# Layer 1 of a two-layer graph network: loaded relation rows pass through two PSUM banks on their way to the edge products

### Which function is being tuned?

```python
h_src = h_hc[src]
r_uv = r_hc[edge_type]
m = clifford_linear(h_src * r_uv, msg_w, msg_b)
gate = sigmoid(r_uv.reshape(r_uv.shape[0], -1) @ gate_w.T + gate_b)
m = m * gate[:, :, None]
norm = maximum(deg_src[src] * deg_dst[dst], 1.0) ** (-0.5)
m = m * norm[:, None, None]
h_agg = segment_sum(m, dst, num_segments=num_nodes)
h_out = clifford_linear(h_hc + h_agg, upd_w, upd_b)
```

### Which lines change?

ScalarE copies each loaded tile of relation rows (257 of its columns) from SBUF to one of two PSUM banks that layer 1 had left unused, in turn. VectorE's one product over three tiles becomes three products, one per tile, each with the gathered rows from SBUF and the relation rows from a bank. Two new semaphores order this: a copy waits for the load and for the product that last read its bank, and a product waits for its copy. ScalarE makes the first two copies of a group before it copies the gather indices, which wait for the group's gather, and the third after it. TensorE's matmul of a loaded tile waits for that tile's product, where it waited for the one over all three.

```diff
--- before.py
+++ after.py
@@ -202,6 +202,8 @@
         type_bank_forward, type_bank_backward = bank[5], bank[6][:, W1:W1 + P]
         row_bank_forward, row_bank_backward = (bank[6], bank[7]), (bank[6],)
         iota_bank = bank[7][:, 0:P]
+        early_bank = [bank[5], bank[6]]
+        assert EARLY == (3, 3) and BY_PE == (1, 1)
         types_bf = onehot[0]
         type_bank = bank[SUM_BANKS]
         row_bank = [[bank[SUM_BANKS + 1 + BY_PE[0] * q + t] for t in range(BY_PE[q])] for q in range(2)]
@@ -378,6 +380,8 @@
         iota_kept = sem("iota_kept")
         tile_product_ready = sem("tile_product_ready")
         product_ready = sem("product_ready")
+        early_in_bank = sem("early_in_bank")
+        early_product_ready = sem("early_product_ready")
         summed1 = sem("summed1")
         acc1_added = sem("acc1_added")
         staged_ready = sem("staged_ready")
@@ -873,17 +877,31 @@
                     act.wait_ge(rows_gathered[q], i * GATHERED)
                 act.copy(gather_idx[q][:, :], rec_col(i, q, 1)).then_inc(idx1_ready, 1)
 
+            def early_to_bank(i, q, s):
+                act.wait_ge(early_rows_in[q], i * 16 + 16)
+                act.wait_ge(early_product_ready, i * sum(EARLY) + (q * EARLY[0] + s + 1))
+                act.copy(early_bank[(q * EARLY[0] + s) % 2][:, 0:C + 1], rg[q][:, s * W1:s * W1 + C + 1]
+                         ).then_inc(early_in_bank, 1)
+
             type_columns(0, 0, True)
             indices1(0, 0, True)
             type_columns(0, 1, True)
             copy_types(0, 1, True)
             indices1(0, 1, True)
+            act.wait_ge(nodes_ready, NB + BN)
+            act.sem_inc(early_product_ready, 2)
             with act.Fori(1, PAIRS) as i:
                 for q in range(2):
                     type_columns(i, q, False)
                     copy_types(1 - q, i * 2 + q, False)
+                    early_to_bank(i - 1, q, 0)
+                    early_to_bank(i - 1, q, 1)
                     indices1(i, q, False)
+                    early_to_bank(i - 1, q, 2)
             copy_types(1, G, False)
+            for q in range(2):
+                for s in range(EARLY[q]):
+                    early_to_bank(PAIRS - 1, q, s)
 
 
             def stage(b, p):
@@ -1341,11 +1359,12 @@
             def products(i, q):
                 n = i * 2 + (q + 1)
                 dve.wait_ge(rows_gathered[q], i * GATHERED + GATHERED)
-                dve.wait_ge(early_rows_in[q], i * 16 + 16)
                 dve.wait_ge(summed1, n * UNROLL)
-                dma_rows = slice(0, EARLY[q] * W1)
-                dve.tensor_tensor(product[q][:, dma_rows], hg[q][:, dma_rows], rg[q][:, dma_rows],
-                                  ALU.mult).then_inc(tile_product_ready, 1)
+                for s in range(EARLY[q]):
+                    here = slice(s * W1, s * W1 + C + 1)
+                    dve.wait_ge(early_in_bank, i * sum(EARLY) + (q * EARLY[0] + s + 1))
+                    dve.tensor_tensor(product[q][:, here], hg[q][:, here], early_bank[(q * EARLY[0] + s) % 2][:, 0:C + 1],
+                                      ALU.mult).then_inc(early_product_ready, 1)
                 for t in range(BY_PE[q]):
                     here = slice((EARLY[q] + t) * W1, (EARLY[q] + t) * W1 + C + 1)
                     dve.wait_ge(rel_rows_ready, i * sum(BY_PE) + (q * BY_PE[0] + t + 1))
@@ -1718,7 +1737,7 @@
                     pe.wait_ge(onehot1_ready, n)
                     for s in range(UNROLL):
                         if s < UNROLL - 1:
-                            pe.wait_ge(tile_product_ready, i * sum(BY_PE) + (q * BY_PE[0] + 1 + max(0, s - EARLY[q] + 1)))
+                            pe.wait_ge(early_product_ready, i * sum(EARLY) + (q * EARLY[0] + s + 3))
                         else:
                             pe.wait_ge(product_ready, n + 2)
                         pe.wait_ge(acc1_added, n * UNROLL + (s - SUM_BANKS + 1))
```

### What does the profiler show before the change?

One profiled execution on the slowest core, in us unless ns is written; L12 is line 12 of the kernel. 1 busy time (PEld: TensorE's weight loads), 2 busy tenths in 40 slices (PEclk: granted clock), 3 DMA queues, 4 the chain that ended last, 5 costly groups with the idle time before them and its releaser, 6 DMA issues.

```text
span 3747.4 us, 98070 instructions
## 1 busy us (share of the span) xinstructions
PE 2974.9 (79%) x23260; PEld 2522.7 (67%) x23261; DVE 2681.1 (72%) x8884; ACT 1426.5 (38%) x5320; POOL 2570.3 (69%) x2670
## 2 busy tenths in 40 slices
PE   6999999999998677778777777667667776766765
PEld 3988888888888566666666666555555555555554
DVE  6766666666665566666666666778788788888868
ACT  2665655665666444444444444321111111111113
POOL 2777777777777777777777777047777777777750
PEclk8999999999999899999999999889999999999988
DMA  4333333333332455555555556346666666666662
GB/s 120 106 105 107 105 104 105 105 107 104 104 106 103 127 143 145 142 143 142 144 142 145 142 140 132 65 128 184 171 177 180 173 176 181 175 174 183 176 124 69
DMA packets 375748, 506.42 MB, mean 135 GB/s; under 512 B 186609, under 2 KB 234297, under 8 KB 375597
## 3 DMA queue, kind: packets, MB, share of 16 engines
q0 software_dynamic: 98736, 234.36, 24.3%
q1 hardware_dynamic: 207465, 178.27, 17.0%
q10 hardware_dynamic: 69520, 93.50, 7.2%
HBM read 345.52 MB, written 160.33 MB: 135 GB/s over the span
## 4 chain that ended last, share of the span: by engine, by line
issue 28%; POOL 19%; DVE 17%; SPq 16%; DMA 12%; PE 4%; DVEq 4%; POOLq 0%; ACT 0%; ACTq 0%
POOL ring L604 16%; SPq L455 9%; SPq L406 6%; DMA records<-edge_records 5%; DVE acc L1361 5%; DMA ring<-scaled_nodes,gather_idx 4%; DVE onehot_w L1329 3%; DVE ring L1336 3%; POOL rows_by_source L589 2%; DVEq L406 2%; DVE product L1352 2%; PE bank L1725 2%; DVE product L1347 1%; PE bank L1679 1%; DMA rows_by_source<-ring,scatter_idx 1%
## 5 line engine op out<-in xcount | busy, mean ns | idle before, releaser
L623 POOL DMA_INDIRECT ring<-scaled_nodes,gather_idx x880 | 852.2, 968 | 423.8 <-issue 411.8
L589 POOL DMA_INDIRECT rows_by_source<-ring,scatter_idx x880 | 862.5, 980 | 300.5 <-issue 222.3
L1552 PE MATMUL bank<-rel_parts,acc 125*128 125x258 bf16 x7920 | 960.8, 274 | 101.3 <-DVE acc L1114 100.1
L604 POOL DMA_INDIRECT ring<-in_x_dram,gather_idx x880 | 834.9, 949 | 296.6 <-issue 283.3
L1552 PEld LDWEIGHTS bank<-rel_parts,acc 125*128 125x128 bf16 x7920 | 756.2, 98 | 246.6 <-DVE acc L1114 141.2
L1725 PE MATMUL bank<-product,onehot_w 128*128 128x257 f32 x1760 | 495.3, 405 | 358.4 <-DVE product L1347 350.8
L1725 PEld LDWEIGHTS bank<-product,onehot_w 128*128 128x128 f32 x1760 | 310.0, 196 | 452.7 <-issue 422.4
L1361 DVE TENSOR_TENSOR acc<-acc,bank 128x257 f32 x880 | 372.1, 423 | 109.6 <-PE bank L1725 29.3
L1198 DVE TENSOR_TENSOR acc<-acc,bank 128x129 f32 x880 | 255.1, 290 | 262.7 <-PE bank L1615 173.5
L874 ACT CAST gather_idx<-records 128x4 int32 (+1 forms) x220 | 43.3, 197 | 1008.7 <-DMA ring<-scaled_nodes,gather_idx 1008.7
L1708 PE MATMUL bank<-rel_parts,ring 125*128 125x257 bf16 x2640 | 375.5, 278 | 0.2 <-DVE ring L1336 0.2
(11 more groups left out here) (207 smaller groups left out, 4195.2 us busy)
## 6 DMA issues: line engine op xcount, KB each, us to landing
ring<-early_relation_rows SPq DMA_DIRECT2D x220, 387.0 KB, 3.8
ring<-rows_by_source SPq DMA_DIRECT2D x220, 325.0 KB
early_relation_rows<-product ACTq DMA_DIRECT2D x220, 258.0 KB
early_relation_rows<-product ACTq DMA_DIRECT2D x220, 129.0 KB
records<-edge_records SPq DMA_DIRECT2D x880, 2.0 KB
rows_by_source<-ring,scatter_idx POOLq DMA_INDIRECT x880
ring<-in_x_dram,gather_idx POOLq DMA_INDIRECT x880
ring<-scaled_nodes,gather_idx POOLq DMA_INDIRECT x880
```

The source lines that it names most:

```text
L589: pool.indirect_dma_start(row_dram, bass.IndirectOffsetOnAxis(ap=scatter_idx[m][:, s:s + 1], axis=0), out_rows[m][:, s * W0:(s + 1) * W0], ...
L604: pool.indirect_dma_start(xg[q][:, s * H:(s + 1) * H], None, x_halves, bass.IndirectOffsetOnAxis(ap=gather_idx[q][:, s:s + 1], axis=0)).th ...
L623: pool.indirect_dma_start(hg[q][:, s * W1:(s + 1) * W1], None, h_dram, bass.IndirectOffsetOnAxis(ap=gather_idx[q][:, s:s + 1], axis=0)).th ...
L1552: mm = pe.matmul(banks[t][:, 0:W1], early_onehot[q][:, c0:c0 + P], rel_part[part][:, k * W1:(k + 1) * W1], start=(part == 0 and k == 0), s ...
```

### How long did it take before?

| | |
|---|---|
| time, median of 3 (lowest to highest) | 3755.49 us (3752.39 to 3759.91) |
| the profiled execution's own time, its span | 3749.41 us, 3747.4 us |
| busy share of the span: TensorE, VectorE, ScalarE, GpSimd | 79%, 72%, 38%, 69% |
| chain that ended last, shares: issue, GpSimd, VectorE, SyncE's queue, DMA | 28%, 19%, 17%, 16%, 12% |
| from 2500 to 3560 us, inside layer 1's edge loop: VectorE, GpSimd gathers, ScalarE busy | 916.5, 786.8, 133.6 us of 1060 |

### Faster or slower?

New time over old: 1.0021, so close to no change.

The changed kernel takes 3762.03 us (median of 20 runs, 3758.91 to 3765.78) against 3754.41 us before (median of 20, 3747.94 to 3761.48): a ratio of 1.0021, 95% interval 1.0014 to 1.0028. The profiled execution took 3762.51 us with a span of 3759.6 us, 12.2 us above the span before.

A forecast was written before the change was run, and what follows sets the result against it. VectorE and GpSimd run almost level in layer 1's edge loop; VectorE's added 114 us, less 65 to 75 us absorbed by its gather waits, leaves about 45 us: 3755 + 45 = 3800 us, range 3768 to 3835 us.

The forecast's parts named there:

- add 0.52 us to VectorE's work: Layer 1's edge loop: the fourth product ends at 1.82 us instead of 1.30 us, so VectorE gets 0.52 us more per group.
- the earlier sums don't help: Layer 1's edge loop: TensorE's earlier sums save nothing, since VectorE adds them only after its one-hots, which move back too.
- The hand-overs: Between VectorE's products and ScalarE's third copy: 0.13 us each, two of them before the third product starts at 1.06 us.
- The copy itself: ScalarE's copy into a bank before the third product: 0.38 us, taken from its copy of 258 columns.
- The wait that was to absorb: VectorE's waits for gathers, 85.9 us in 203 groups: 65 to 75 us of the added time was to vanish there.
- the forecast of 45 us: Whole kernel: about 45 us of VectorE's added time remain, which GpSimd then spends waiting for products.
- 114 and some 70 us: VectorE over 220 groups: 114 us added by the products, of which its waits for gathers absorb 65 to 75 us.
- hardly ever held GpSimd up: GpSimd before the change: gathers issued with 0.34 us between them, so it hardly ever waits for a buffer.
- The way to the other side: Three-tile product's two SBUF reads had slowed GpSimd's gathers and copies hide better: about 3740 us; chance of faster 0.11.

### Why the prediction failed: VectorE got back what its products lost

**The main cause.** The change was to add 0.52 us to VectorE's work on each group of four tiles. It added next to nothing: 0.02 us in a pair of like groups (4.87 to 4.89 us), 0.05 us in the mean of all groups (5.23 to 5.28 us, waits included). The four products do take longer, 1.62 us in place of 1.30 us, but TensorE now starts a group's sums 0.56 us after the products begin, where it started them after 1.25 us, and VectorE's additions come 0.34 us sooner. With TensorE's sums held back until all three loaded products were done, and nothing else altered, they start after 1.42 us, and the kernel took 3819.26 us in place of 3762.03 us. In the changed kernel the earlier sums are thus worth 57 us, and without them the change would have cost 1.7% in place of 0.2%. They are worth that only where VectorE has the longer way: with one product per tile, all read from SBUF and without copies, the sums start as early, yet the kernel takes 3754.65 us, as much as before the change, since VectorE then waits longer for the gathers (0.73 us of idle time before a group's first product, 0.51 us before the change).

**The step that failed.** The prediction held that the earlier sums don't help, "since VectorE adds them only after its one-hots". That is right as to order and wrong as to what ended last. In the kernel before, the additions started 0.12 us after the end of the one-hot types (3009.80 to 3009.92) and 0.05 us after the one-hot destinations; after the change both start 0.08 to 0.09 us before the instruction ahead of them ends. So the additions had waited for the sums, twice per group. Most of these gaps are too short for the profile to name what ended them, but there are 220 groups. Without this help the time, 3819 us, would have lain inside the forecast's range, so this step carried the miss; two wrong sizes, which follow, pulled against each other.

**The hand-overs.** The prediction took 0.13 us for each hand-over between VectorE and ScalarE, from the gap between two dependent additions. Those are two instructions of one engine. From the end of the first product (3007.28, by its 0.42 us) to the copy (3007.32), and from the copy's end (3007.70) to the third product (3007.73), it took 0.04 and 0.03 us. The third product starts 0.87 us after the first, not 1.06 us; the product block grew by 0.32 us, not by 0.52 us, which is 44 us less over 220 groups. The copy itself, 0.375 us, was right.

**The wait that was to absorb.** Of VectorE's 85.9 us of waits for gathers, 65 to 75 us were to disappear, since only "part" was register loads. Nearly all of it was. VectorE stood idle for 0.19 or 0.67 us before the products of most groups of the kernel before, whether or not the profile named a gather, and between 2500 and 3600 us only some 17 us of 106.4 us lay above that. With the sums held back, where VectorE had the longest way of all these kernels, still 98.4 us were left in the same stretch. So over 220 groups at most some 18 us could be absorbed, and the forecast of 45 us was the difference of two terms, 114 and some 70 us, that were both too large.

**What the change still costs.** A gather may start only when the product that last read its buffer is done, and it starts 0.80 us after that. In the kernel before, this hardly ever held GpSimd up, as the prediction said: 5 gathers of 841. After the change 106 of 834 start so, since the products end later, and later gathers bring VectorE's next rows later. When GpSimd could start its first two gathers after the first two products, the kernel took 3739.97 us, and the median pair of groups 10.21 us in place of 10.40 us; 0.19 us over 110 pairs is 21 us, against 22 us measured. When the third product read SBUF and waited for no copy, and so released the buffers 0.20 us sooner, the kernel took 3747.65 us.

**The way to the other side.** The prediction named it: the three-tile product's two reads from SBUF slow GpSimd's gathers, and the copies hide better than thought, so that the time falls to about 3740 us. The first part was so, the fall was not. One gather in eight before was stretched, 16.9 us in all between 2500 and 3600 us; with every product reading a bank it is 0.8 us. With the products split but all read from SBUF the gathers are stretched by 20.7 us and the kernel takes 3754.65 us, as much as before the change; with only the third tile's rows read from SBUF it is 9.2 us and 3747.65 us. The Trainium skill, "SBUF — State Buffer", section "Who interferes with whom", says that a VectorE instruction with two SBUF inputs contends with a GpSimd instruction that reads SBUF. The trace agrees: the stretched gathers end 0.81 to 0.83 us after such a product, and they are gone where it has one SBUF input. What the copies win here they lose again, since the third waits for the first product's bank.

**The balance.** Between 2500 and 3600 us, which holds some 209 of the 220 groups, GpSimd's long gaps between gathers grew by 26 us with the later products, and the gathers themselves took 16 us less, since the banks took the second read from SBUF away. The 10 us left agree with the 11 us by which the mean group grew, and with the 12.2 us between the two profiled spans; the medians of 20 runs differ by 7.6 us.

### What carries over to other kernels?

When one large instruction is split, look not only at its own length but at what its first part releases: here a 0.32 us longer product block was paid back by sums that start 0.69 us sooner, although the trace before named TensorE as VectorE's releaser for only 17.2 us in 1060 us. Before counting a wait as spare time, compare it with the idle time before the same instruction where nothing is waited for: here 85.9 us put down to the gathers held some 18 us that could be absorbed. Then follow the buffer it waits for around its loop, and ask whether the engine that waits also releases it. A bank as VectorE's second operand spared GpSimd's gathers a stall of 16 us here, but two banks for three tiles put a copy between the products.

### What did the runs show of the hardware?

- An indirect gather that begins while VectorE runs a product with two SBUF operands is stretched until 0.81 to 0.83 us after that product ends; the longest took 1.64 us in place of 0.95 us. Gathers that began in the product's last 0.05 us, or up to its start, kept 0.95 us. Since 0.82 us is 0.13 us less than an undisturbed gather takes, an estimate from these two times is that what is held up lies within the gather's first 0.13 us.
- A hand-over between VectorE and ScalarE through a semaphore showed 0.03 to 0.04 us; from the end of VectorE's product to the start of the GpSimd gather that it released it was 0.80 us (106 gathers of the changed kernel).
- With the sums held back, TensorE stood idle for 1.97 us ahead of the sums at 3003.40 us, and the granted clock then fell to 0.50 (1.2 GHz). The four matmuls of two sums took 1.92 us at that clock, where they take 1.13 us at full clock. From 2500 to 3560 us this kernel had 27 spells at half clock, 92 us in all, against 10 spells and 34 us in the changed kernel and 9 spells and 37.5 us in the kernel before.
